# New order of the loads, engines and small tables ahead of the second attention

**Trace summary.** How to read it: one execution, slowest core, us unless ns; L and a number is a source line. 1 busy time by engine, 2 the same in 40 slices (tenths; PEclk the granted TensorE clock), 3 DMA queues, 4 the chain that set the end, 5 groups by cost and what they waited for, 6 DMA issues and landing times.

```text
span 158.9 us, 2328 instructions; the slowest of 8 cores (153.5 to 158.9 us)
## 1 busy us (share of the span) xinstructions
PE 136.8 (86%) x873; PEld 98.4 (62%) x873; DVE 100.7 (63%) x179; ACT 61.3 (39%) x106; POOL 75.0 (47%) x65
## 2 busy tenths in 40 slices
PE   7389995999866967984989898999999999999953
PEld 7277994996533645873767675575758484645731
DVE  0246999948997978446265997969191908422542
ACT  3149054528366061602174458254353223310110
POOL 5100507395999902949063469936666503110010
PEclk9999998555998799998799999999999999999975
DMA  3998999999407630009998080191857000000001
GB/s 86 236 281 273 342 330 334 318 320 332 202 2 276 258 74 0 2 12 301 311 353 342 4 264 0 31 417 82 313 214 260 8 0 0 0 2 4 0 0 66
DMA packets 6615, 26.43 MB, mean 166 GB/s; under 512 B 2283, under 2 KB 3051, under 8 KB 3660
## 3 DMA queue, kind: packets, MB, share of 16 engines
q1 hardware_dynamic: 6316, 25.79, 47.4%
q10 hardware_dynamic: 288, 0.49, 1.0%
HBM read 26.02 MB, written 0.26 MB: 165 GB/s over the span
## 4 chain that ended last, share of the span: by engine, by line
PE 49%; DVE 26%; DMA 7%; POOL 7%; issue 5%; SPq 2%; ACT 2%; DVEq 0%; POOLq 0%
PE products L1063 14%; PE products L913 12%; DMA eye_r<-in_eye_r 7%; DVE wl L273 7%; PE products L866 4%; PE products L1027 3%; POOL qx L561 2%; DVE kT L607 2%; PE products L1048 2%; PE products L985 2%; PE products L1071 2%; POOL wl L273 2%; DVE xn L140 2%; DVE kpad L663 2%; DVE S L651 2%
## 5 line engine op out<-in xcount | busy, mean ns | idle before, releaser
L273 POOL TENSOR_TENSOR wl<-ring,wh 128x1024 fp32r<-128x1024 f32 x12 | 33.7, 2819 | 0.8 <-ACT wh L259 0.8
L1063 PE MATMUL products<-ring,oT 128*128 128x512 f32 x56 | 26.2, 605 | 0.0
L259 ACT ACTIVATE wh<-ring 128x1024 fp32r<-128x1024 f32 x24 | 24.3, 1049 | 0.0
L273 DVE TENSOR_TENSOR wl<-ring,wh 128x1024 fp32r<-128x1024 f32 x12 | 23.5, 1981 | 0.0
L561 POOL TENSOR_TENSOR qx<-qx,tables 128x256 f32<-128x256 f32 x16 | 12.9, 827 | 16.3 <-ACT qx L441 16.3
L866 PEld LDWEIGHTS products<-kpad,qx 64*128 64x128 f32 x128 | 17.4, 223 | 1.6 <-ACT kpad L362 1.1
L866 PE MATMUL products<-kpad,qx 64*128 64x128 f32 (+3 forms) x128 | 17.7, 308 | 0.1
L1063 PEld LDWEIGHTS products<-ring,oT 128*128 128x128 f32 x56 | 9.9, 189 | 11.4 <-issue 11.4
L566 POOL TENSOR_TENSOR S<-S,srec 128x256 f32<-128x256 f32 x8 | 7.4, 926 | 15.5 <-DVE srec L739 15.5
L727 DVE TENSOR_TENSOR S<-products,cap 128x256 f32<-128x256 f32 x8 | 3.4, 424 | 15.9 <-PE products L1027 15.9
L136 POOL TENSOR_TENSOR norm_rstd<-norm_moments,norm_power 128x1 f32<-128x1 f32 x4 | 2.2, 554 | 22.6 <-DVE norm_moments L128 22.6
(11 more groups left out here) (142 smaller groups left out, 240.8 us busy)
## 6 DMA issues: line engine op xcount, KB each, us to landing
ring<-in_weights SPq DMA_DIRECT2D x23, 1024.0 KB, 10.7
small<-in_small ACTq DMA_DIRECT2D x1, 346.0 KB, 6.3
x<-in_x SPq DMA_DIRECT2D x1, 256.0 KB, 5.4
ctx_rows<-in_ctx SPq DMA_DIRECT2D x1, 256.0 KB, 7.1
S<-in_ctxT SPq DMA_DIRECT2D x1, 256.0 KB, 9.2
tables<-in_tables SPq DMA_DIRECT2D x1, 256.0 KB, 13.0
PT<-in_router_A SPq DMA_DIRECT2D x1, 136.0 KB, 2.4
ctx_rows<-in_B SPq DMA_DIRECT2D x1, 128.0 KB, 2.7
```

The costliest lines, as they stand in the source:

```text
L259: act.activation(parts(use)[0][:, steps], piece(*use)[:, steps], ACT.Copy).then_inc(s["w_hi"], 1)
L273: eng.tensor_tensor(low[:, steps], piece(*use)[:, steps], high[:, steps].bitcast(F32), ALU.subtract)\
L1063: last = pe.matmul(out1_ps[:], left[:, h], w[:, h], start=(g == 0 and h == 0), stop=(g == GROUPS - 2 and h == GH - 1))
```

**Old kernel.**

| what | value |
| --- | --- |
| time, median of 3 runs | 161.08 us (159.74 to 161.29) |
| profiled execution: its own time, span of the slowest core | 160.72 us, 158.9 us |
| busy: TensorE, VectorE, ScalarE, GpSimd | 86%, 63%, 39%, 47% |
| mean granted TensorE clock of the slowest core | 0.916 of full |
| chain that ended last: TensorE, VectorE, DMA, GpSimd | 49%, 26%, 7%, 7% |
| 12 products of one split piece, late in the kernel (L913) | 2.81 us |
| VectorE's idle time before its first adapter mix, at 15.99 us, ended by the `eye_r` transfer | 1.10 us |
| VectorE's four steps of the A mix, 21.70 to 29.7 us (L604, L607) | 0.48 + 0.75 + 4.30 us |
| first scores limited on VectorE (L618); first scores of the second attention (L1027) | at 19.65 us; at 84.18 us |
| one output projection in plain float32, late in the kernel (L1063) | 3.63 us |

**Reference program.**

```python
x = x + tanh(g_xattn[0]) * windowed_attention(layernorm(x), ctx)   # 8 heads of 8, window 16
x = x + tanh(g_ffn[0])   * lora_linear(layernorm(x))               # base kernel + mixed adapters + shared adapter
x = x + tanh(g_xattn[1]) * rotary_attention(layernorm(x), ctx)     # 32 query heads, 8 key/value heads of 128
x = x + tanh(g_ffn[1])   * top2_lora_experts(layernorm(x))
# lora_linear: A_eff = einsum('bn,nri->bri', gate, lora_A); B_eff = einsum('bn,nor->bor', gate, lora_B)
# rotary_attention: q = rope(x @ wq), k = rope(ctx @ wk), v = ctx @ wv; softmax(q k / sqrt(128)) v @ wo
```

**Patch.** The order of the weight pieces and of all engines' lists up to the second attention is new, and the ring has eight buffers. Keys and values of the second attention are multiplied in plain float32 instead of split. The scores of the two sequences alternate instruction by instruction. The tables `gcol` and `eye_r` come inside the transfer of the small tables, and the shared adapter comes in place, beside zeros. The softmax steps of the first attention are done in pairs of chunks; the A mix and the q0 low part stand behind the normalisation.

```diff
-USES = [("lora_b", 0), ("lora_a", 0), ("k", 0), ("k", 1), ("v", 0), ("kernel", 0), ("q", 0), ("q", 1), ("v", 1), ("q", 2), ("q", 3)]
+USES = [("lora_b", 0), ("k", 0), ("lora_a", 0), ("v", 0), ("kernel", 0), ("q", 0), ("k", 1), ("q", 1), ("v", 1), ("q", 2), ("q", 3)]
...
-RING = 7
-SPLIT = [use for use in USES if use[0] in ("k", "v", "q")]
+RING = 8
+SPLIT = [use for use in USES if use[0] == "q"]
 NTH = {use: n for n, use in enumerate(SPLIT)}
 PARTS = 4
-LOW_BY = {use: ("dve" if use in (("k", 1), ("q", 0), ("v", 1), ("q", 3)) else "pool",) * 2 for use in SPLIT}
+LOW_BY = {("q", g): ("dve" if g in (0, 3) else "pool",) * 2 for g in range(4)}
...
-                      ("bias", 4), ("gates", 4)):
+                      ("bias", 4), ("gates", 4), ("eye_r", RANK), ("gcol", LORA_CHUNKS)):
...
-        cTh, cTl = al.sb("cTh", [P, KT, P], F32R), al.sb("cTl", [P, KT, P], F32R)
+        ctxT = al.sb("ctxT", [P, KT, P])
...
-        ctxT = S0[:, CHUNKS - 1].rearrange("p (k m) n -> p k (m n)", k=KT)
...
-        gcol, eye_r = al.sb("gcol", [P, LORA_CHUNKS]), al.sb("eye_r", [P, RANK])
...
+            load_weights(0)
             sp.dma_start(ctxT[:], a["ctxT"].rearrange("(k p) t -> p k t", p=P)).then_inc(s["ctxT_in"], 16)
-            load_weights(0)
+            load_weights(1)
             sp.dma_start(tables[:], a["tables"]).then_inc(s["tables_in"], 16)
-            sp.dma_start(gcol[:], a["gate"]).then_inc(s["gate_in"], 16)
-            sp.dma_start(eye_r[:], a["eye_r"]).then_inc(s["gate_in"], 16)
-            sp.dma_start(a_shared[:], a["A_shared"].rearrange("(k p) r -> p k r", p=P)).then_inc(s["lora_in"], 16)
+            load_weights(2)
+            sp.dma_start(a_all[:], a["A_shared"]).then_inc(s["lora_in"], 16)
             sp.dma_start(b_all[RANK:INNER], a["B_shared"]).then_inc(s["b_in"], 16)
-            for n in range(1, RING):
+            for n in range(3, RING):
                 load_weights(n)
...
-            for half in range(HALVES):
+            def keep_k0(half):
                 cols = slice(half * D // HALVES, (half + 1) * D // HALVES)
                 act.wait_ge(s["k0"], half + 1)
                 act.activation(kpad[:, PAD + cols.start:PAD + cols.stop], k0_ps[half][:, 0:D // HALVES], ACT.Identity,
                                bias=bias[:, 1:2]).then_inc(s["k0_ev"], 1)
+            keep_k0(0)
+            keep_k0(1)
...
-            act.wait_ge(s["ctxT_in"], 16)
-            act.activation(cTh[:], ctxT[:], ACT.Copy).then_inc(s["chi"], 1)
...
+            keep_values(0)
+            keep_values(1)
             exp0(0)
-            split_high(act, "k", 0)
-            exp0(1)
-            keep_values(0)
-            keep_turned0(0)
-            split_high(act, "k", 1)
-            exp0(2)
-            keep_values(1)
-            keep_turned0(1)
-            exp0(3)
-            split_high(act, "v", 0)
+            for c in range(1, CHUNKS):
+                if c > 1:
+                    keep_turned0(c - 2)
+                exp0(c)
             keep_k(0)
-            keep_turned0(2)
-            keep_turned0(3)
+            for c in (2, 3):
+                keep_turned0(c)
+            split_high(act, "q", 0)
             act.wait_ge(s["b_eff"], 1)
             act.activation(b_all[0:RANK], b_ps[0:RANK], ACT.Copy).then_inc(s["b_ev"], 1)
+            split_high(act, "q", 1)
+            keep_v(0)
+            act.wait_ge(s["t1"], 1)
+            act.activation(xnT[:].rearrange("p k n -> p (k n)"), t1_ps[:], ACT.Copy).then_inc(s["t1_ev"], 1)
+            keep_kT(0)
+            act.wait_ge(s["lora_in"], 16)
             act.wait_ge(s["aT"], 1)
             act.activation(a_all[:, :, 0:RANK], aT_ps[:, 0:KT * RANK].rearrange("p (k r) -> p k r", r=RANK), ACT.Copy)\
                .then_inc(s["aT_ev"], 1)
-            split_high(act, "q", 0)
-            split_high(act, "q", 1)
-            keep_k(1)
-            split_high(act, "v", 1)
-            act.wait_ge(s["t1"], 1)
-            act.activation(xnT[:].rearrange("p k n -> p (k n)"), t1_ps[:], ACT.Copy).then_inc(s["t1_ev"], 1)
             act.wait_ge(s["axT"], 1)
             act.activation(axT[0:2 * RANK], axT_ps[0:2 * RANK, 0:P], ACT.Copy).then_inc(s["axT_ev"], 1)
-            keep_kT(0)
-            split_high(act, "q", 2)
...
-            keep_v(0)
+            keep_k(1)
+            split_high(act, "q", 2)
+            keep_q(0)
+            keep_q(1)
             keep_kT(1)
-            keep_q(0)
+            keep_qT(0)
             split_high(act, "q", 3)
-            keep_q(1)
-            keep_qT(0)
+            exp1(0)
             keep_v(1)
-            exp1(0)
             keep_qT(1)
...
-            pool.wait_ge(s["lora_in"], 16)
-            pool.tensor_copy(a_all[:, :, RANK:], a_shared[:]).then_inc(s["shared"], 1)
-            pool.wait_ge(s["chi"], 1)
-            pool.tensor_tensor(cTl[:], ctxT[:], cTh[:].bitcast(F32), ALU.subtract).then_inc(s["clo"], 1)
-            divide0(0)
-            split_low(pool, 0, "k", 0)
-            divide0(1)
-            split_low(pool, 1, "k", 0)
-            divide0(2)
-            for half in range(2):
-                split_low(pool, half, "v", 0)
+            for c in range(CHUNKS - 1):
+                divide0(c)
             rotate_k(0)
+            norms[1].root(pool)
             for half in range(2):
                 split_low(pool, half, "q", 1)
-            norms[1].root(pool)
+            norms[2].root(pool)
             rotate_k(1)
-            norms[2].root(pool)
...
-            dve.wait_ge(s["gate_in"], 32)
...
-            for c in range(LORA_CHUNKS):
+            for c in range(2):
...
-            for c in range(CHUNKS):
-                limit0(c)
-                if c:
-                    total0(c - 1)
-                largest0(c)
-                if c:
-                    inverse0(c - 1)
-                less_max0(c)
-                if c < LORA_CHUNKS // 2:
-                    for part in (2 * c, 2 * c + 1):
-                        mix(a_sum, "a_sum", ("lora_a", 0), part)
-            total0(CHUNKS - 1)
-            inverse0(CHUNKS - 1)
-            dve.wait_ge(s["rec0"], CHUNKS)
-            dve.tensor_tensor(S0[:, CHUNKS - 1], S0[:, CHUNKS - 1], over_span(srec0, CHUNKS - 1), ALU.mult)\
-               .then_inc(s["norm0_last"], 1)
-            for half in range(2):
-                split_low(dve, half, "k", 1)
-            for half in range(HALVES):
+            def join0(half):
...
+            def add0(half):
...
-                if half == 0:
-                    for part in range(2):
-                        split_low(dve, part, "q", 0)
+            for half in range(HALVES):
+                pair = (SEQS * half, SEQS * half + 1)
+                for c in pair:
+                    limit0(c)
+                for c in pair:
+                    largest0(c)
+                    less_max0(c)
+                for c in pair:
+                    total0(c)
+                    inverse0(c)
+                    if half == 0:
+                        mix(b_sum, "b_sum", ("lora_b", 0), 2 + c)
+            dve.wait_ge(s["rec0"], CHUNKS)
+            dve.tensor_tensor(S0[:, CHUNKS - 1], S0[:, CHUNKS - 1], over_span(srec0, CHUNKS - 1), ALU.mult)\
+               .then_inc(s["norm0_last"], 1)
+            join0(0)
+            add0(0)
+            join0(1)
+            add0(1)
             norms[1].join_parts(dve)
             norms[1].apply(dve, xn[:], x[:])
+            for c in range(LORA_CHUNKS):
+                mix(a_sum, "a_sum", ("lora_a", 0), c)
             for half in range(2):
-                split_low(dve, half, "v", 1)
+                split_low(dve, half, "q", 0)
...
-            enter0(k0_ps[0], 1, ctx_rows, 0, s["k0"])
+            for half in range(HALVES):
+                enter0(k0_ps[half], 1, ctx_rows, half, s["k0"])
             pe.wait_ge(norms[0].applied, 1)
             for half in range(HALVES):
                 enter0(q0_ps[half], 0, xn, half, s["q0"])
-                if half == 0:
-                    enter0(k0_ps[1], 1, ctx_rows, 1, s["k0"])
...
-            def score0(c):
-                half, b = divmod(c, SEQS)
+            def score0(half):
                 pe.wait_ge(s["qx_act"], ACT_HEADS * (half + 1))
                 pe.wait_ge(s["qx_dve"], (HEADS0 - ACT_HEADS) * (half + 1))
                 if half:
-                    pe.wait_ge(s["lim0"], c - SEQS + 1)
-                rows = slice(b * SEQ, b * SEQ + SEQ)
+                    pe.wait_ge(s["lim0"], SEQS * half)
                 for slot in range(SLOTS):
                     n, width = half * SLOTS + block_of(slot), min(STREAM, (SLOTS - slot) * SPAN)
-                    last = pe.matmul(s0_ps[b][:, slot * SPAN:slot * SPAN + width], qx[rows, n].rearrange("p h t -> p (h t)"),
-                                     kpad[rows, n * STRETCH:n * STRETCH + width], start=True, stop=True)
-                last.then_inc(s["score0"], 1)
+                    for b in range(SEQS):
```

(145 more changed lines are left out.)

**Outcome.** The kernel now needs 4.8% more time.

The changed kernel is slower: 168.88 us (median of 4, 167.47 to 171.16) against 160.98 us, a ratio of 1.0476 with a 95% interval of 1.0374 to 1.0579. That is 7.7 us more by the ratio, where 150 us had been forecast. In some executions the cores of a die show a lower granted clock and the time is some per cent longer: the ratios leave such executions out, but the profiled ones of the changed kernel (171.16 us) and of the old kernel with late tables (177.13 us) are of this kind, so stretches are compared as medians over the cores.

A forecast was written before the change was run, and what follows sets the result against it. The prediction took one VectorE chain to bound the kernel up to the second attention, TensorE the steady loop after it. From 161 us, less 19, plus 7 to 8, it expected about 150 us, with 143.5 to 156.5 holding 8 times in 10.

The forecast's parts named there:

- From the normalised rows to the first scores 6 to 8 us later: Second attention: its first scores come 6 to 8 us later, counted from the normalised rows, the feed-forward's 2 us included.
- The rows of the first normalisation 19 us earlier: Up to the first normalisation: its rows, out at 62.0 us before, should be out near 43 us, 19 us earlier.
- the 11.3 us for the two subtractions taken off VectorE's way: Before the first joined attention: two low-part subtractions, 5.51 and 5.79 us; one goes, one moves behind the normalisation, saving 11.3 us.
- the 2 of the feed-forward: Between normalisation and addition of the feed-forward result: the A mix and q0 subtraction now stand there, costing about 2 us.
- GpSimd's list: After the second normalisation: GpSimd rotates the second key half (4.9 us), subtracts q2 (4.84 us), only then forms q0's sines.
- The steady loop: From the first scores of the second attention on: bound by TensorE and unchanged.
- one chain through VectorE, with both adapter mixes in it: Up to the second attention: VectorE, not TensorE, was the bound; the score chain ran from 19.7 to 41.7 us.
- about 8 in the softmax (the A mix, the pairs, the table wait): First attention's softmax: A mix out (5.5 us), paired scores (1 to 2 us), VectorE's 1.1 us idle for table loads.

**Why the prediction was wrong.**

**The main cause.** The change made the transfers of the last layer's expert tables late, and VectorE waited for them with the finished feed-forward products lying ready. The ring of weight buffers grew from seven to eight and the order of the pieces changed, so a call that is placed by counting pieces ended up behind a load that waits for the feed-forward products. On the slowest core VectorE stood idle 14.24 us until 72.23 us, 9 of them after the products were done at 63.3 us. With the transfers issued three pieces earlier and nothing else altered the changed kernel took 158.85 instead of 168.88 us; with the transfers untouched and only VectorE's router sum moved behind the second normalisation it took 157.17 us; and the same lateness put into the old kernel took it from 160.96 to 173.9 us.

**The steps that failed.** Three terms of the prediction's sum were off, the first by the most:

- "From the normalised rows to the first scores 6 to 8 us later" measured 20.6 us (13.2 to the first query product, 7.4 from there). It put the wait for the expert tables at nothing, and that wait was worth 10.2 us. The prediction looked at what moved in the lists, and this line had not moved; but it had the diff's `RING` and `USES` and the line with `RING + 4` before it.
- "The rows of the first normalisation 19 us earlier" measured 13.1 us. The term that failed is the 11.3 us for the two subtractions taken off VectorE's way: 2.3 us came of them, as the waits for TensorE behind them grew.
- Without the table wait the rows-to-scores term still measured 11 us, not 6 to 8: 3.0 for the 2 of the feed-forward, and 8.0 for GpSimd's list, where 4 to 6 are left of the 6 to 8.

The table wait alone does not account for the miss: with it gone the kernel took 158.85 us, about 9 us above the 150 forecast.

**What the prediction had right.** GpSimd's list did hold the second attention: it begins to rotate the second key half at 78.64 us, subtracts q2 for 5.11 us and forms the first sines only at 87.86 us, and from the first query product to the first scores it takes 7.4 us more than before. With the tables early, and the sines put ahead of the q2 subtraction, this stretch fell from 17.05 to 10.0 us and the time from 158.85 us (0.9865 of the kernel before) to 154.7 us (0.9597), so this second loss is shown as well. The steady loop is indeed unchanged, at 8.57 us a round.

**The rows, step by step.** The prediction counted from the slowest core before: 62.0 less 19 gives 43 us. On the median core the rows came at 60.25 us before and at 47.15 us after (45.7 to 52.1 over the cores). The 19 us were made of about 8 in the softmax (the A mix, the pairs, the table wait) and 11.3 for the two subtractions behind it. Measured on the median core, the end of the softmax moved from 40.0 to 29.5 us, 10.5 us and more than thought, while the stretch from there to the rows only shrank from 20.25 to 17.95 us: 2.3 us for the 11.3 that were taken out.

The prediction called the way before one chain through VectorE, with both adapter mixes in it. That was misread. On the slowest core it went over the last block of scores on TensorE, and VectorE waited for that with the A mix already done (the same wait, 0.5 to 3.4 us, stands on seven of the eight cores). From the chain of waits, and then from the timeline, of the kernel before:

```profile
27.51 6.98 PE products L866 x32
```

```profile
25.39 4.30 DVE L607 SCALAR_TENSOR_TENSOR kT<-ring,gcol,kT 128x512 f32<-128x512 f32 x2
...
34.51 0.69 DVE L618 TENSOR_TENSOR S<-products,small 128x512 f32<-128x512 f32 x1 [2.31 <-PE products L866]
```

So part of the A mix cost nothing there. What made up for it was sized at 1 to 2 us or not at all: the score products took 59 instead of 113 ns each, and VectorE's last step 0.81 instead of 2.90 us. That the softmax came out no later than forecast is in part luck.

Behind the softmax VectorE's work went and its waits for TensorE came. The changed kernel, slowest core:

```profile
30.13 0.81 DVE L652 TENSOR_TENSOR S<-S,srec 128x512 f32<-128x512 f32 x1
...
40.14 0.48 DVE L634 SCALAR_TENSOR_TENSOR x<-products,small,x 128x256 f32<-128x256 f32 x1 [7.25 <-PE products L921]
...
43.18 1.88 PE L957 MATMUL products<-kT,small 128*32 128x512 f32 x2 [3.08 <-DVE kpad L627]
...
46.26 0.48 DVE L634 SCALAR_TENSOR_TENSOR x<-products,small,x 128x256 f32<-128x256 f32 x1 [3.22 <-PE products L921]
```

VectorE's first addition waits 7.25 us (5.3 on the median core) for a join product that TensorE forms only behind the whole second attention product, and its second join stands behind that addition. The small B product, 1.88 us at a granted clock of about half, stands before the second join product, and the second addition waits 3.22 us. And GpSimd begins the q1 subtraction at 48.24 us, just ahead of VectorE's normalised rows, which then take 2.56 instead of 0.55 us. With the B product behind the second join product, the q1 subtraction behind the A mix and the tables early, the rows came at 43.6 us, 4.15 us earlier than with the early tables alone. Only 2.3 of these 4.15 us reached the time.

VectorE's 2.56 us begin 0.06 us after the first of GpSimd's two halves (48.24 to about 50.6 us) and end 0.3 us after it; with GpSimd waiting, the same instruction takes 0.55 us. The Trainium skill, "SBUF — State Buffer", section "Who interferes with whom", calls the port pair of the two engines an exclusive lock, and the trace agrees: 2.56 us beside GpSimd, 0.55 us alone.

**The feed-forward leg.** It was sized at 2 us for the A mix and the q0 subtraction in front of the addition. With the tables early the first query product comes 16.1 us after the rows, against 13.1 before: 3.0 us, near in size. The way was another, though: on the slowest core with the early tables VectorE has both done at 56.65 us and then waits 4.39 us for TensorE's products before it adds at 61.65 us. The A mix counts because TensorE waits 1.6 us for it ahead of these products, a wait that is gone in the kernel in which the mix no longer ran beside GpSimd; the q0 subtraction holds nothing up. On four of the cores the second half of the kernel product also ran wholly or partly at the low clock level, 2.6 to 3.6 instead of 1.97 us, and these are the four with 16.9 to 17.0 instead of 15.3 us.

**The sum, redone.** The prediction: -19 and +7 to 8. Measured on the median core: -13.1 (rows), +10.2 (tables, 26.3 less 16.1), +3.0 (feed-forward leg), +7.4 (GpSimd's list), together +7.5 us, beside 7.7 us by the ratio. With the tables early the kernel's own rows give -12.5, +3.0 and +8.0, together -1.5 us; its median span fell by 1.55 us, and its time, 0.9865 of the kernel before, by 2.2 us.

**Still open.** TensorE's second attention product has a gap of 0.6 to 3.6 us after its first 28 instructions on every core, which the chain of waits puts down to nothing; no run was made for it. The transfers give a hint: on every core an instruction transfer (queue q8) starts within a window of 0.5 us that opens 2.4 to 3.2 us before the gap ends, although the end itself lies anywhere from 32.2 to 38.6 us. A wait for the program's own code would fit, but is not shown. From 30 to 40 us TensorE's granted clock was 0.50 to 0.60 on every core of the changed kernel, against 0.50 to 0.92 before; what of the 17.95 us behind the softmax this costs was not taken apart. Nor is it traced why the old kernel with late tables lost 3.3 us more than the wait explains, or how much of the spread between cores comes from the granted clock. The plain products, the score pairs and the transfer of the small tables were not taken apart from each other.

**What to carry to other kernels.**

When a diff changes a ring's depth or the order of its pieces, work out again, for every load that is placed by a count or stands behind another in the queue, what it now waits for, also for loads that the diff doesn't touch; then look on each engine for the instruction that waits for that load and ask what stands behind it that is already due. A wait for data that only a later layer needs does not belong in front of work on the critical path. Work taken off one engine's list pays only up to the next wait on the same way: here 11.3 us of VectorE's work gave 2.3 us, because its next steps then waited 7.25 and 3.22 us for products of TensorE. And when the chain of waits says "issue" for many microseconds, look at the other engines' idle times in that stretch: here one line of the timeline named the transfer.

**What the runs showed of the hardware.**

The changed kernel's 64 score products on the two halves of the rows, in turn, take 3.76 us (timeline, TensorE):

```profile
13.93 3.76 PE L851 MATMUL products<-kpad,qx 64*128 64x128 f32 x64 [0.19 <-DVE qx L582]
```

The kernel before, with one sequence after the other:

```profile
13.38 10.82 PE L866 MATMUL products<-kpad,qx 64*128 64x128 f32 x96
```

That is 59 against 113 ns each, both starting at the high clock level. The Trainium skill, "TensorE: Matmul & The Clock Gate", section "Part 3: Packing small matmuls — row/col tiling", has products on different row groups run in the array at the same time; the trace agrees, with a factor of 1.9 for two groups of 64 rows. The new order alternates the output buffers too, and no run separates the two.

TensorE's granted clock differs from core to core within one execution of the same program (0.859 to 0.916 in the changed kernel), and the spans go with it only roughly: 159.9 us at 0.916, 167.1 us at 0.859, but the longest, 169.3 us, at 0.882.
